# First edge layer: the inverse roots of two layer norms by integer guess and Newton steps on VectorE, in place of a power on GpSimd

## What was changed

GpSimd's list in this block loses the power and keeps only the gathers. VectorE gets a new step `powers` at the head of each round, ahead of `shift1` and `shift2`: an arithmetic shift of the variance's bits, a subtraction from the constant 1597463007, and three Newton steps of three instructions, eleven instructions on 128x8 values. Each but the last waits on a semaphore for the one before it, through a helper `link` that was local to `inverse_roots` and now stands outside it. Scratch are two tiles `shq` that this block did not use.

```diff
-                    def powers(s):
-                        pool.wait_ge(set_d, 2)
-                        after(pool, eps1_d, min(s, EGR - 1))
-                        after(pool, eps2_d, s - 2)
-                        after(pool, x1_d, min(s - 2, EGR - 1))
-                        after(pool, x2_d, s - 4)
-                        nc.gpsimd.tensor_tensor(rsq[s % 2][:, :], veq[s % 2][:, :], mhalf[:, 0:2 * J], ALU.pow).then_inc(rstd_d, 1)
-
                     gather_src(0)
-                    for k in range(EGR + 5):
-                        staged(k - 3, EGR + 2, powers)
+                    for k in range(EGR):
                         staged(k + 1, EGR, gather_src)
                         staged(k, EGR, gather_dst)
...
+                    links = [0]
+
+                    def link(ins):
+                        links[0] += 1
+                        ins.then_inc(root_d, 1)
+                        dve.wait_ge(root_d, links[0])
+
+                    def powers(s):
+                        dve.wait_ge(set_d, 2)
+                        after(dve, eps1_d, min(s, EGR - 1))
+                        after(dve, eps2_d, min(s - 2, EGR - 1))
+                        v, y, t, seed = veq[s % 2][:, :], rsq[s % 2][:, :], shq[0][:, :], shq[1][:, :]
+                        link(nc.vector.tensor_scalar(seed.bitcast(I32), v.bitcast(I32), 1, None, ALU.arith_shift_right))
+                        link(nc.vector.tensor_scalar(seed.bitcast(I32), seed.bitcast(I32), -1.0, 1597463007.0, MUL, ADD))
+                        after(dve, x1_d, min(s - 2, EGR - 1))
+                        after(dve, x2_d, s - 4)
+                        for n in range(3):
+                            guess = y if n else seed
+                            link(nc.vector.tensor_tensor(t, guess, guess, MUL))
+                            link(nc.vector.scalar_tensor_tensor(t, t, -0.5, v, MUL, MUL))
+                            last = nc.vector.scalar_tensor_tensor(y, t, 1.5, guess, ADD, MUL)
+                            if n < 2:
+                                link(last)
+                        last.then_inc(rstd_d, 1)
...
                     inverse_roots()
                     for k in range(EGR + 6):
+                        staged(k - 3, EGR + 2, powers)
                         staged(k - 3, EGR, shift1)
                         staged(k - 5, EGR, shift2)
                         staged(k - 4, EGR, residual2)
```

More of the change, by code:

```diff
@@ L2075, in _ @@
                         nc.vector.memset(veq[q][:, :], 1.0).then_inc(set_d, 1)
-                    def inverse_roots():
[L2078 to L2083, removed]
+                    links = [0]
[20 more added lines that the diff above has]
+                        last.then_inc(rstd_d, 1)
+                    def inverse_roots():
                         w = 2 * ET
```

## The computation

```python
def _layernorm(x, axis=-1, eps=1e-05):
    m = jnp.mean(x, axis=axis, keepdims=True)
    v = jnp.var(x, axis=axis, keepdims=True)
    return (x - m) / jnp.sqrt(v + eps)

# layer 0
msg = jnp.concatenate([x[row], edge_attr], axis=1)
h = jax.nn.elu(msg @ W1a + b1a) @ W1b + b1b
summed = jax.ops.segment_sum(h, col, num_segments=n)
counts = jax.ops.segment_sum(jnp.ones((h.shape[0],), dtype=h.dtype), col, num_segments=n)
agg = summed / jnp.maximum(counts, 1.0)[:, None]
z = jnp.concatenate([x, agg], axis=1)
L0 = jax.nn.elu(z @ W2a + b2a) @ W2b + b2b
x = _layernorm(x + L0, axis=-1)
# layer 1 (its product for the edges' own rows is made in the same stage)
x = _layernorm(x + _L1_gnn_ref(x, edge_index, L1_gnn_W), axis=-1)
```

## Where the time went without the edit

| what | us |
|---|---|
| median of three executions | 4557.67 |
| the profiled execution, its own time | 4558.09 |
| its span in the profile | 4556.0 |
| busy in the span: TensorE / VectorE / GpSimd / ScalarE | 3551.9 / 3387.3 / 3119.7 / 2201.7 |
| GpSimd's power (line 1929), 27 times, median of one | 1.670 |
| first power / last power starts at | 1097.5 / 1553.7 |
| VectorE's first shift (line 2100), 25 times: first / last starts at | 1099.2 / 1545.2 |

### Its profile

How to read it: one execution, slowest core, us unless ns; L and a number is a source line. 1 busy time by engine, 2 the same in 40 slices (tenths; PEclk the granted TensorE clock), 3 DMA queues, 4 the chain that set the end, 5 groups by cost and what they waited for, 6 DMA issues and landing times. The chain is left out here.

```text
span 4556.0 us, 59418 instructions
## 1 busy us (share of the span) xinstructions
PE 3551.9 (78%) x14977; PEld 2216.1 (49%) x14977; DVE 3387.3 (74%) x10483; ACT 2201.7 (48%) x4450; POOL 3119.7 (68%) x2777
## 2 busy tenths in 40 slices
PE   5687777756777566669998999999699768687975
PEld 3465555543444456634444555555344367564321
DVE  6878887865666598856654888888788689797964
ACT  1366666641433377733335777777233323223732
POOL 1377888756777488867764888888568657362557
PEclk9888989888999887789998999999899889898988
DMA  3244444433333377634442433443334278684863
GB/s 87 89 127 119 124 122 120 117 98 93 96 96 95 88 206 206 202 108 139 141 139 88 130 130 130 133 133 126 104 121 129 90 214 255 152 194 145 273 188 113
DMA packets 463646, 621.80 MB, mean 136 GB/s; under 512 B 71541, under 2 KB 220204, under 8 KB 463308
## 3 DMA queue, kind: packets, MB, share of 16 engines
q1 hardware_dynamic: 402700, 534.09, 38.1%
q0 software_dynamic: 54912, 83.37, 8.7%
q10 hardware_dynamic: 5696, 0.55, 0.1%
HBM read 402.95 MB, written 218.46 MB: 136 GB/s over the span
## 5 line engine op out<-in xcount | busy, mean ns | idle before, releaser
L1180 PE MATMUL ps<-big,Whh 128*128 128x512 f32 x1176 | 538.4, 594 | 0.5 <-ACT big L1385 0.5
L697 PE MATMUL ps<-W2b,hid 128*128 128x128 f32 x1568 | 249.5, 326 | 197.9 <-DVE rN L882 197.9
L1600 PE MATMUL ps<-big,We 128*128 128x512 f32 x800 | 355.5, 597 | 10.9 <-DVE agg L1776 5.8
L697 PEld LDWEIGHTS ps<-W2b,hid 128*128 128x128 f32 x1568 | 236.8, 237 | 235.2 <-issue 233.4
L1180 PEld LDWEIGHTS ps<-big,Whh 128*128 128x128 f32 x1176 | 213.5, 192 | 214.8 <-issue 212.0
L1213 POOL TENSOR_TENSOR big<-big 128x512 f32<-128x512 f32 x196 | 248.0, 1285 | 71.1 <-ACT big L1207 71.1
L712 ACT ACTIVATE hid<-ps,b 128x512 f32<-128x512 f32 x196 | 134.0, 686 | 299.4 <-PE ps L690 289.3
L594 POOL DMA_INDIRECT me<-node_tab,ix x208 | 217.8, 1047 | 72.7 <-issue 53.1
L1750 DVE SCALAR_TENSOR_TENSOR big<-r2N,zN 128x512 f32<-128x512 f32 x400 | 254.3, 689 | 9.3 <-ACT zN L1661 5.5
L601 POOL DMA_INDIRECT meta<-me,rank_ix x208 | 213.7, 1028 | 63.1 <-issue 60.6
L1198 DVE SCALAR_TENSOR_TENSOR big<-ps,bhh,hid 128x512 f32<-128x512 f32 x196 | 146.6, 748 | 139.5 <-ACT hid L1191 135.7
(11 more groups left out here) (403 smaller groups left out, 10829.8 us busy)
## 6 DMA issues: line engine op xcount, KB each, us to landing
xN<-x_tab SPq DMA_DIRECT2D x196, 256.0 KB, 3.2
h_tab<-yN SPq DMA_DIRECT2D x124, 256.0 KB, 2.4
krow<-key_row SPq DMA_DIRECT2D x100, 256.5 KB, 4.5
agg<-in_xt SPq DMA_DIRECT2D x98, 256.0 KB, 3.3
big<-x_tab SPq DMA_DIRECT2D x98, 256.0 KB, 3.2
x_tab<-hid SPq DMA_DIRECT2D x98, 256.0 KB, 3.6
agg<-x_tab SPq DMA_DIRECT2D x98, 256.0 KB, 2.9
x_tab<-zN SPq DMA_DIRECT2D x98, 256.0 KB, 2.0
```

The costliest lines, as they stand in the source:

```text
L697: last = nc.tensor.matmul(OUT0[:, spans[j]], hid1[g % 2][:, c, spans[j]], W2b[:, c, :], start=(c == 0), stop=(c == 1))
L1180: last = nc.tensor.matmul(bank[:, :], Whh[:, l, c * D:(c + 1) * D], h, start=True, stop=not both)
L1600: last = nc.tensor.matmul(MS[:, :], We[:, l * NTYPE + t, :], masked[g % 2][:, t, :], start=(t == 0), stop=(t == NTYPE - 1))
```

## On the chip

Run time went up by 0.6%.

| | before | after |
|---|---|---|
| median of 14 executions, us | 4553.66 | 4581.31 |
| lowest to highest | 4545.72 to 5173.95 | 4559.29 to 4610.27 |
| span of the profiled execution | 4556.0 | 4580.2 |
| VectorE's shift for the first norm: first / last starts at | 1099.2 / 1545.2 | 1095.1 / 1571.9 |

The ratio is 1.006, with a 95% interval of 1.0039 to 1.0081: slower by 27.65 us in the medians. From the first shift to the last, 24 rounds, 446.0 us have become 476.8. (One execution of before took 5173.95 us; without it the median of before is 4552.46.)

The account below looks back on a forecast made before the run. The prediction took a loop over VectorE, ScalarE and TensorE to bound the first edge layer: 2.3 us of chain replace 1.3 us of waiting, 1.0 us times 25 rounds is 25 us, forecast 4581 us, range 4566 to 4594.

Parts of the forecast that it names:

- The step that failed: First edge layer, each round: the 17.5 us from VectorE's shift to the next second ELU do not change.
- Bound by a loop and not by busy engines: First edge layer: a loop over VectorE, ScalarE and TensorE closes each 18.6 us round; VectorE's 127 us waiting is its return.
- GpSimd's relief: First edge layer: GpSimd losing its powers is worth nothing beyond the 1.3 us a round already counted.
- 0.20 to 0.21 us an instruction: VectorE's chain between second ELU and shift: estimated price of each dependent instruction, 2.3 us for eleven.
- The time of 4581 us: Whole kernel: forecast time, range 4566 to 4594 us, with chance 0.73 of slower.
- 25 us for the loop: First edge layer: the gap from ELU to shift grows by 2.3 - 1.3 = 1.0 us, times 25 rounds.
- The way to the other side: If ScalarE's copy does not need the shift, VectorE's idle 5 us hide the chain: 4525 us; chance of faster 0.07.

## Looking back

### Why the prediction was right on the time, and the step that failed

**What made the kernel slower.** The chain of eleven dependent VectorE instructions stands in a loop that closes every round of the first edge layer: second ELU, inverse root, shift, ScalarE's normalise, its copy behind it, TensorE's hidden product, exponential, ELUs. The gap from ELU to shift was 1.28 us on average with GpSimd's power (0.48, 1.69 and 1.68 us in turn) and is 2.22 us with the chain (2.19 and 2.25 in turn): 0.93 us a round. With that, and 0.22 us a round of lower clock, the kernel went from 4553.66 to 4581.31 us. That this place in the loop is the cause, and not the work, is shown by two kernels in which ScalarE's copy was put ahead of its normalise: the one with the chain took 4480.53 us, the one with the power 4527.52 us. The same change then makes the kernel 47 us faster, where in the given order it makes it 27.65 us slower.

**The step that failed.** I read one round and held that its 17.5 us from the shift to the next ELU do not change. They are 17.47 us when TensorE has its full clock, before and after alike, but 19.17 us in one round of three before and 19.05 us in one round of two after, because the granted clock (the share of its full clock that TensorE is given) falls to half behind TensorE's pause ahead of the hidden product. The clock costs 0.57 us of a mean round before (1.70 us in one of three) and 0.79 us after (1.58 us in one of two): 0.22 us a round that my sum lacked. With three spare products a round put into that pause the kernel after fell from 1.006 to 1.0001 of the kernel before. The trace has 1222 ns for an instruction of the hidden product whose median is 593 ns. By the Trainium skill, "TensorE: Matmul & The Clock Gate", section "What's actually happening", the array has two clocks, 1.2 and 2.4 GHz, and the lower one is the idle state; the trace agrees on the two levels, while of two pauses as long (2.99 and 2.94 us) only one had the fall behind it.

**Point by point.**
- Bound by a loop and not by busy engines: right. In the kernel after VectorE waited 131.4 us for the exponential and still could not hide the chain. With a spare power of the same size left on GpSimd, where nobody waits for it, the ratio stayed at 1.0060, so GpSimd's relief gave nothing back.
- 0.20 to 0.21 us an instruction, from a wide chain's gap of 0.04 us and a small instruction's 0.16 us: right. They start 0.20 to 0.21 us apart in most cases, and two fewer Newton steps, six instructions, left a round of 18.40 us where 19.66 is the full-clock round with all eleven: 0.21 us each. The Trainium skill, "VectorE: DVE Perf Modes", section "Rules for kernel authors", says to lower the number of chained instructions; that six fewer took 0.21 us each off the round agrees. By the same page's formula for a 32-bit tensor_tensor add, (N+151)/0.96 ns (section "The TRN2 errata — SBUF-src ops pay a fixed extra latency per instruction"), an estimate for 8 columns is 166 ns, and the median of the chain's tensor_tensor multiplications is 166 ns.
- The time of 4581 us: its sum had 25 us for the loop. The measured rounds give (20.47 - 19.32) x 25 = 29 us, of which the gap is 23 and the clock 6 (0.93 and 0.22 us a round), and the next block starts 3.8 us sooner behind the last store: 25 us, where the profiled executions differ by 24.2 and the medians by 27.65. The clock and that start were both left out and in part cancelled. The agreement to less than 1 us with 4581.31 us is luck besides: my base was the first median, 4557.67 us, and that of 14 executions is 4.0 us lower; and 4557.67 + 25 is 4582.7, which I put at 4581 without saying why.
- The way to the other side, 4525 us if the shift does not hold the copy: it was not so in this order of ScalarE's list. Where it was made so, by putting the copy ahead of the normalise, the kernel took 4480.53 us.

**Still open.** Why GpSimd's first gather of the next block comes 3.0 us after the end of the last store's issue in all five kernels in which VectorE makes the roots, and 6.9 us after it in the three in which GpSimd's power makes them (1557.60 to 1564.47 us before), was not found. It is not GpSimd's list alone: with the spare power left in it, it was 3.0 us. Open too is what decides which of two equal pauses brings the clock down.

### What to carry to other kernels

An engine's idle time is room for more work only if the wait behind it is not the return of the same loop: follow the loop once around, and compare the gap that goes with the gap that comes. A chain of small dependent instructions costs its count, here 0.20 to 0.21 us each, and an order of two independent steps on a third engine (here a copy behind a normalise) can decide whether that count matters at all. Before multiplying one round by their number, list the starts of one instruction over many rounds: an uneven beat shows a second term, such as the clock.

### What was not expected of the hardware

- The clock of TensorE fell at pauses that came once a round of about 20 us. In the steady rounds shown here it fell behind pauses of 2.45 us (before) and 2.94 us (after), and then in one round of three and one of two; pauses of 2.44 us (before) and 2.99 us (after) in the rounds between had no fall behind them. With one Newton step in place of three (pause 1.69 us) and with the spare products (0.34 us) the steady rounds show none. With the copy ahead of the normalise and GpSimd's power, the clock was 0.92 in a round (1360.03 to 1380.24 us) in which TensorE had paused 2.00 us for a gather. The mean clock differs from execution to execution: among the executions of the kernel after, the one of 4559.29 us has a mean clock of 0.918, and the one of 4610.27 us 0.908. That the spread of times comes from this was only argued.
- Three spare 128x512 products a round, 2.74 us of TensorE's time, made the kernel after 0.0059 of its time faster, some 27 us.
- GpSimd's power on 128x8 values takes 1.67 us, ten times a VectorE instruction on the same values; all eleven of the chain together take 2.3 us (1364.32 to 1366.61). Two independent small VectorE instructions start 0.08 us apart (the two shifts, 1366.64 and 1366.72 us), dependent ones 0.20 us.
